# Folding by head pair for all batches at once, VW transposed by DMA, and both layer norms of the first loop on ScalarE

## The chip, the cores and the metric

The kernel runs on one core of a Trainium2 chip. The metric is the device time of one execution in microseconds (us), measured on that core. TensorE does the matmuls and transposes, VectorE (DVE), ScalarE (ACT) and GpSimd (POOL) the elementwise work, SyncE (SP) issues most of the DMAs. Each engine works off its own queue in order, and they meet at semaphores.

## What is computed

x has 4 batches of 1024 rows (positions) with 256 columns; the context has 4 x 77 rows of 256. Four residual blocks follow one another:

```
x = x + xattn0(layernorm(x), ctx)     # one head of 256, key mask, softmax over 77 keys
x = x + ffn0(layernorm(x))            # token shift, r = sigmoid(xr Wr^T), k = relu(xk Wk^T)^2, r * (k Wv^T)
x = x + xattn1(layernorm(x), ctx)     # 16 heads of 64, softmax over 77 keys
x = x + ffn1(layernorm(x))            # gate, up, down with fake quantisation, 704 wide
```

layernorm(x) is (x - mean) / sqrt(var + 1e-5) over the 256 columns. The token shift mixes each row of the normalised x with the row before it: `xr = mu_r * x + (1 - mu_r) * x_prev`, and xk alike.

For the third block the queries' projection is folded into the keys and the output projection into the values, so that the kernel needs, for every batch, G = Wq_h K_h^T (256 x 77 for each of the 16 heads, "G1") and VW = V_h Wo_h (77 x 256 for each head, "VW1", kept with the 16 x 77 = 1232 keys on partitions, in 10 chunks of 128). Each is held as two float16 parts, high and low. G1 and VW1 depend on the context alone.

## The kernel before

x lies in SBUF as 32 tiles of 128 rows (`x_sb`), 8 tiles a batch. A prologue loads the weights, transposes some of them and folds block 0. Then come two loops over the tiles and the feed-forward.

**The first loop** does blocks 0 and 1 for the 32 tiles and, beside them, the folding for block 3. It is written as `step` once for every engine; `run_steps` calls it for the steps s = -1 to 33, three times eight of them inside a hardware loop. In step s an engine works on layer norm 1 of tile s+1 (`ln1`), on the attention of tile s (`att`), on layer norm 2, its transpose and the token shift of tile s-1 (`mix`), and on the matmuls of the channel mixing and the last update of tile m = s-2 (`ffn`). Every flag of these turns off at the ends of the loop.

What each engine does in a step, in the order of its queue:

- TensorE: transposes xn1 of tile s (L1426); keys and values of one pair of heads of one batch (2 + 2 matmuls, 77 columns); scores of tile s from xT1 and G0 (77 columns); k and r of tile m; transposes xn2 of tile s-1 (L1459); the folding of the pair, G (2 matmuls, 154 columns) and VW (one or two chunks of 128 keys, 256 columns each); transposes the probabilities (L1480); v of tile m; the attention output of tile s. A float32 matmul appears in the trace as two instructions, called halves here. All matmuls are recorded at the helper's line L1374.
- VectorE: places keys and values into zero-padded tiles `KTz` and `VTz` (L1073, L1077), adds the bias to the scores (L1087), normalises xn2 of tile s-1 (L1057), statistics and aggregate of layer norm 1 (L1042, L1047) and epsilon (L1053), the softmax's maximum and reciprocal, the low half of G (L1111), normalises xn1 of tile s+1 (L1057 again), mixes (L1123, four instructions), updates x with the attention (L1129), the low half of VW (L1135), statistics of layer norm 2 of tile s, y2 of tile m (L1146), aggregate and epsilon of layer norm 2.
- ScalarE: xT1 out of PSUM (L738), relu (L743), exp (L747), tanh (L752), xT2 out of PSUM (L757), the high halves of G and VW (L766, L772), the transposed probabilities (L777).
- GpSimd: the carried column of the shift (L585), k squared (L593), the power -1/2 of layer norm 1 (L570), the shifted difference dx (L601), the power of layer norm 2 (L570), x + y2 (L608).

There are 32 (batch, pair) units, one a step from step 2 on, and G1 and VW1 are written batch by batch. Steps 0 to 2 also hold one-time work on VectorE and GpSimd (`prepare`: bounds of the weights, their maximum over partitions, the scales and the additive mask).

**The second loop** does block 3 and layer norm 4, fully written out (`step3`, s = -2 to 36). Its two norms are already normalised by ScalarE (L843, L854) with one power for both (L651) and shifts by GpSimd (L655, L658). Its tiles are transposed by DMAs that SyncE issues (L503, L508, L514). The weights of the last block are loaded by SyncE once the first loop's TensorE work is done (L457).

## Time and profile before

| | us |
|---|---|
| three runs | 647.20, 650.73, 649.98 |
| median of the runs | 649.98 |
| profiled execution, its own time | 648.28 |
| its span (first to last instruction) | 646.4 |
| granted TensorE clock, mean over the span | 0.951 of 2.4 GHz |
| TensorE busy | 546.6 (85%) |
| VectorE busy | 499.3 (77%) |
| ScalarE busy | 377.9 (58%) |
| GpSimd busy | 371.8 (58%) |

The profile's timeline gives each instruction's start and length, and in brackets how long its engine had been idle before it and which instruction's end released it. Starts are in microseconds from the start of the span. "x4" merges consecutive instructions of one form. "PEclk" is the clock granted to TensorE, 1.00 for 2.4 GHz and 0.50 for 1.2 GHz.

### The profile page before, as it was taken

How to read it: one execution, taken by the hardware profiler on the slowest of the kernel's cores; microseconds unless marked ns; L12 is line 12 of the kernel's file. 1: busy time of each engine (PE TensorE's matmuls, PEld its weight loads, DVE VectorE, ACT ScalarE, POOL GpSimd, SP SyncE). 2: the span in 40 equal slices, each digit the busy share in tenths (PEclk: the TensorE clock that was granted, in tenths of full speed). 3: DMA queues.
4: the chain of work that ended last, by engine and by line, in shares of the span. 5: the costliest groups of instructions: out<-in, count | busy, mean ns of one | idle time of the engine just before them, and what ended most of it. 6: DMA issues, size and time to landing. Idle time of an engine off the chain costs nothing.

```text
span 646.4 us, 12308 instructions
## 1 busy us (share of the span) xinstructions
PE 546.6 (85%) x3492; PEld 400.5 (62%) x3492; DVE 499.3 (77%) x1414; ACT 377.9 (58%) x992; POOL 371.8 (58%) x528
## 2 busy tenths in 40 slices
PE   3864999999999999957997899999999985689386
PEld 2643878787878778843665566767667664233164
DVE  3585887888778888846897888988989883599566
ACT  1211334333433334336798888987988873599792
POOL 2011444334443444334887899998998984499530
PEclk9956999999999999988999999999999998699789
DMA  8910000000000000041558896565675663333198
GB/s 277 348 40 0 3 1 2 0 0 0 0 0 0 0 0 2 2 134 25 108 99 137 149 167 114 113 99 99 123 116 105 100 109 63 83 82 82 36 339 276
DMA packets 134474, 55.47 MB, mean 86 GB/s; under 512 B 117214, under 2 KB 130069, under 8 KB 134421
## 3 DMA queue, kind: packets, MB, share of 16 engines
q1 hardware_dynamic: 129573, 45.36, 33.4%
q0 software_dynamic: 3744, 9.31, 4.2%
q8 instruction: 23, 0.38, 0.2%
q10 hardware_dynamic: 1104, 0.17, 0.2%
q14 instruction: 30, 0.25, 0.1%
HBM read 12.88 MB, written 4.19 MB: 26 GB/s over the span
## 4 chain that ended last, share of the span: by engine, by line
issue 26%; POOL 19%; PE 17%; DVE 15%; DMA 12%; ACT 8%; SPq 1%; DVEq 1%; POOLq 1%; ACTq 0%
PE bank L1374 16%; DMA work<-work 11%; POOL work L634 7%; DVE small L1042 3%; POOL small L570 3%; POOL work L601 3%; POOL work L625 2%; POOL small L651 2%; ACT work L901 2%; ACT work L757 1%; DVE small L1312 1%; DVE work L1057 1%; DVE work L1233 1%; DMA arena<-in_L_xattn_Wo 1%; DVE small L1201 1%
## 5 line engine op out<-in xcount | busy, mean ns | idle before, releaser
L1374 PE MATMUL bank<-arena,work 128*128 128x256 f16 (+2 forms) x1536 | 225.9, 299 | 30.2 <-DMA work<-work 30.0
L1374 PEld LDWEIGHTS bank<-arena,work 128*128 128x128 f16 x1536 | 148.7, 98 | 93.5 <-DMA work<-work 20.6
L1374 PE MATMUL bank<-work 128*128 128x256 f32 (+5 forms) x704 | 136.1, 338 | 11.4 <-POOL work L593 8.5
L570 POOL TENSOR_TENSOR small<-small 128x1 f32<-128x1 f32 x64 | 35.1, 549 | 157.6 <-DVE small L1053 157.6
L1374 PEld LDWEIGHTS bank<-work 128*128 128x128 f32 (+1 forms) x704 | 100.0, 197 | 28.6 <-issue 9.8
L634 POOL TENSOR_TENSOR work<-work 128x770 f16<-128x770 f32 x64 | 85.4, 1356 | 0.6 <-ACT work L828 0.6
L625 POOL TENSOR_TENSOR work<-work,small 128x770 f32<-128x770 f32 x64 | 79.9, 1268 | 2.7
L1201 DVE TENSOR_REDUCE small<-bank 128x5 f32<-128x385 f32 (+1 forms) x96 | 55.0, 573 | 16.8 <-PE bank L1374 16.7
L811 ACT ACTIVATE work<-bank,small 128x77 f32<-128x77 f32 x160 | 64.1, 414 | 1.1
L1042 DVE BATCH_NORM_STATS2 small<-x_sb 128x6 f32<-128x256 f32 (+1 forms) x128 | 51.0, 416 | 1.4 <-ACT arena L717 0.4
L743 ACT ACTIVATE work<-bank 128x256 f32<-128x256 f32 x32 | 12.3, 384 | 63.1 <-PE bank L1374 63.1
L1374 PE MATMUL bank<-work,arena 128*128 128x154 f32 (+3 forms) x272 | 47.8, 302 | 0.6 <-ACT work L717 0.6
L820 ACT ACTIVATE work<-work,small 128x385 f32<-128x385 f32 x64 | 41.6, 649 | 11.4 <-DVE work L1211 11.0
L828 ACT ACTIVATE work<-work 128x770 f16<-128x770 f32 x64 | 45.9, 717 | 2.7 <-POOL work L625 2.6
L1211 DVE TENSOR_TENSOR work<-bank,small 128x385 f32<-128x385 f32 x64 | 38.4, 600 | 6.8 <-DVE small L1201 0.5
L651 POOL TENSOR_TENSOR small<-small 128x2 f32<-128x2 f32 (+1 forms) x37 | 24.9, 673 | 30.3 <-DVE small L1258 20.4
L1374 PEld LDWEIGHTS bank<-work,arena 128*128 128x128 f32 x272 | 40.4, 201 | 2.9 <-issue 1.2
L1111 DVE SCALAR_TENSOR_TENSOR arena<-bank,small,arena 128x308 f32 (+1 forms) x32 | 17.2, 539 | 31.7 <-ACT arena L766 31.7
L1219 DVE TENSOR_REDUCE small<-work 128x5 f32<-128x385 f32 x64 | 37.7, 590 | 2.4 <-ACT work L820 2.2
L1057 DVE TENSOR_SCALAR work<-x_sb,small 128x256 f32 (+1 forms) x64 | 32.9, 514 | 5.7 <-POOL small L570 2.1
L738 ACT ACTIVATE work<-bank 128x256 f32<-128x256 f32 x32 | 12.3, 385 | 42.3 <-PE bank L1426 42.3
L1123 DVE SCALAR_TENSOR_TENSOR work<-work,small 128x128 f32<-128x128 f32 x128 | 36.3, 348 | 0.0
(166 smaller groups left out, 1061.8 us busy)
## 6 DMA issues: line engine op xcount, KB each, us to landing
work<-work POOLq DMA_DIRECT2D x16, 384.0 KB, 4.6
x_sb<-in_x SPq DMA_DIRECT2D x4, 1024.0 KB, 12.0
out_x<-x_sb SPq DMA_DIRECT2D x8, 512.0 KB, 5.4
work<-work POOLq DMA_DIRECT2D x7, 256.0 KB, 2.3
work<-work SPq DMA_TRANSPOSE x104, 3.4
xn<-xn POOLq DMA_DIRECT2D x3, 384.0 KB, 3.3
arena<-in_L_xattn_Wk SPq DMA_DIRECT2D x1, 1024.0 KB, 9.4
arena<-in_L_xattn_Wq SPq DMA_DIRECT2D x1, 1024.0 KB, 11.0
```

The lines of the kernel that those rows point to most:

```text
L570: nc.gpsimd.tensor_tensor(rs, ve, neghalf, ALU.pow).then_inc(n[tag + "_rstd"], 1)
L625: nc.gpsimd.tensor_tensor(part, part, rec3s[:, h0:h0 + nh].unsqueeze(2).to_broadcast([P, nh, L]), ALU.mult).then_inc(n["probs3_ready"], 1)
L634: nc.gpsimd.tensor_tensor(P16[i % 2][:, 1, cols_], es[i % 2][:, cols_], P16[i % 2][:, 0, cols_], ALU.subtract).then_inc(n["P16_ready"], 1)
L651: nc.gpsimd.tensor_tensor(rs34[:, ln], ve34[:, ln], neghalf.to_broadcast([P, ln.stop - ln.start]), ALU.pow)\
L811: last = nc.scalar.activation(es[s % 2][:, h * L:(h + 1) * L], banks[3 * (s % 2)][:, h * L:(h + 1) * L], ACT.Exp, scale=unscale[:, 0:1], b ...
L820: nc.scalar.activation(part, part, ACT.Exp, scale=unscale[:, 0:1]).then_inc(n["exp3_done"], 1)
L828: nc.scalar.activation(P16[i % 2][:, 0, cols_], es[i % 2][:, cols_], ACT.Copy).then_inc(n["P16_high"], 1)
L1042: v.bn_stats(st, tile(i)).then_inc(n[tag + "_stats"], 1)
L1057: v.tensor_scalar(dst, tile(i), mv[:, 0:1], rs, ALU.subtract, ALU.mult).then_inc(n[ready], 1)
L1201: v.tensor_reduce(mx3[:, h0:h0 + nh] if q else nmx, banks[3 * (s % 2) + q][:, 0:nh * L] .rearrange("p (h k) -> p h k", h=nh), AX.X, ALU.ma ...
L1211: v.tensor_tensor(es[s % 2][:, h0 * L:(h0 + nh) * L].rearrange("p (h k) -> p h k", h=nh), banks[3 * (s % 2) + q][:, 0:nh * L].rearrange("p ...
L1374: return nc.tensor.matmul(o_, l, r, start=start, stop=stop)
```

## The change

The change rewrites the first loop, on every engine, and the seam to the second.

- **Folding.** Keys and values are made for one pair of heads and all four batches at once: two matmuls of 308 columns (4 x 77) in each of the first two of four steps (`kv_of`). ScalarE copies them to `K1` and `V1`. A fold unit (`fold_of`, one a step, 32 in all) makes G or VW of one pair for one half of the 256 model columns, two matmuls of 308 columns, each on the 64 rows of one head. The zero-padded tiles are gone.
- **VW by DMA.** VW comes out transposed (model columns on partitions). ScalarE writes the high and VectorE the low part into a ring of four stages, cut at the chunks of 128 keys (`key_pieces`), and SyncE transposes each stage into VW1 by two DMAs, 20 in all (`transpose_vw`). The last four stand behind the loads of the last block's weights and ahead of the second loop's first transpose. TensorE waits for all of VW1 before tile 0's output in the second loop (`all_vw_landed`).
- **Norms.** VectorE makes statistics of layer norm 1 for tile s+2 and layer norm 2 for tile s side by side and adds epsilon to both in one instruction; GpSimd takes one power for both and makes two shifts, -mean x rstd; ScalarE normalises both, with scale and bias, from x.
- **Form.** The hardware loop is gone: `steps1` writes out the steps -2 to 34.

The core of the diff:

```diff
+        def kv_of(u):
+            if 0 <= u < U_LAST and u % 4 < 2:
+                return "KV"[u % 4], u // 4
+            return None, 0
+        def fold_of(u):
+            if not 1 <= u <= U_LAST:
+                return None, 0, 0
+            return (("W", u // 4 - 1, 1), ("G", u // 4, 0), ("G", u // 4, 1), ("W", u // 4, 0))[u % 4]
...
 @block.sync
-            sp.wait_ge(n1["kv_pair_done"], NP * B)
-            sp.wait_ge(n1["g_pair_done"], NP * B)
+            for j in range(LAST_PAIR[0]):
+                transpose_vw(j)
+            sp.wait_ge(n1["kv_done"], ALL_KV)
+            sp.wait_ge(n1["fold_done"], LAST_G)
...
+            for j in LAST_PAIR:
+                transpose_vw(j)
...
 @block.gpsimd, step
-                if ln1:
-                    rstd(n, "ln1", s + 1, ve1, rs1)
-                if att:
-                    rstd(n, "ln2", s, ve2, rs2)
+                    pool.wait_ge(n["ln12_var_eps"], s + 2)
+                    nc.gpsimd.tensor_tensor(rs12[:, ln], ve12[:, ln], neghalf.to_broadcast(...), ALU.pow)
+                    if is_tile(j):
+                        nc.gpsimd.tensor_scalar(nm12[:, 1:2], mv2[:, 0:1], rs12[:, 1:2], -1.0, ALU.mult, ALU.mult)
+                    if is_tile(s + 1):
+                        nc.gpsimd.tensor_scalar(nm12[:, 0:1], mv1[:, 0:1], rs12[:, 0:1], -1.0, ALU.mult, ALU.mult)
...
 @block.scalar, step
+                if is_tile(j):
+                    act.wait_ge(n["ln2_shift"], j + 1)
+                    nc.scalar.activation(xn2, tile(j), ACT.Identity, scale=rs12[:, 1:2], bias=nm12[:, 1:2])
                 if is_tile(s):
                     act.wait_ge(n["xn1_transposed"], s + 1)
                     nc.scalar.activation(xT1..., banks[0][:, 0:D], ACT.Copy)
+                if is_tile(s + 1):
+                    act.wait_ge(n["ln1_shift"], s + 2)
+                    nc.scalar.activation(xn1, tile(s + 1), ACT.Identity, scale=rs12[:, 0:1], bias=nm12[:, 0:1])
...
 @block.tensor, step
-                    for w, o_ in ((Wk1s, 0), (Wv1s, L)):
-                        for c in range(NC):
-                            last = mm(banks[5][:, o_:o_ + L], w[:, c, pp * P:(pp + 1) * P],
-                                      cT[:, c, bass.ds(pb * L, L)], c == 0, c == NC - 1)
+                    for c in range(NC):
+                        last = mm(banks[7][:, 0:BL], w[:, c, p * P:(p + 1) * P], cT[:, c, :], c == 0, c == NC - 1)
...
+                    for e in range(2):
+                        rows = slice(e * DH, (e + 1) * DH)
+                        last = mm(banks[5 + e][:, 0:BL], w[rows, p, c * P:(c + 1) * P], keys[rows, :], True, True)
```

How the rows of the queues move, at the three places that the prediction speaks of. In brackets stands what an instruction waits for.

ScalarE, one step in the middle of the first loop, before (xT1 leaves PSUM at L738, xT2 at L757; the folds' high halves are L766 and L772):

```order
L738 ACTIVATE work<-bank 128x256 [waits xn1_transposed]
L743 ACTIVATE work<-bank 128x256 [waits k_squared,k_done]
L747 ACTIVATE work,small<-work,small 128x77 [waits max0_ready]
L752 ACTIVATE work<-bank 128x256 [waits y2_ready,r_done]
L757 ACTIVATE work<-bank 128x2x128 [waits xT2_carried,xn2_transposed]
L766 ISA [waits g_pair_done]
L766 ACTIVATE arena<-bank,small 128x2x154
L772 ISA [waits vw_done]
L772 ACTIVATE arena<-bank,small 128x512
L777 ACTIVATE work<-bank 77x128 [waits probs0_transposed]
```

The same engine and place after:

```order
L789 ACTIVATE work<-x_sb,small 128x256 [waits xn2_transposed,ln2_shift]
L794 ACTIVATE work<-bank 128x256 [waits xn1_transposed]
L800 ACTIVATE work<-x_sb,small 128x256 [waits ln1_shift]
L807 ACTIVATE work<-bank 128x308 [waits fold_done,kv_done]
L812 ACTIVATE work,small<-work,small 128x77 [waits max0_ready]
L816 ACTIVATE work<-bank 128x256 [waits k_squared,k_done]
L821 ACTIVATE work<-bank 128x256 [waits y2_ready,r_done]
L826 ACTIVATE work<-bank 128x2x128 [waits xT2_carried,xn2_transposed]
L830 ACTIVATE work<-bank 77x128 [waits probs0_transposed]
L842 ACTIVATE arena<-bank,small 128x4x77 [waits fold_done]
L842 ACTIVATE arena<-bank,small 128x4x77
```

The two normalisations (L789, L800) and the copy of keys or values (L807) have come in, the first of them ahead of the copy of xT1 (L794); relu has moved behind exp and the folds' high halves to the end.

VectorE, from the mixing to the end of the step, before (L1042 statistics, L1047 aggregate, L1053 epsilon, L1146 y2):

```order
L1123 SCALAR_TENSOR_TENSOR work<-work,small 128x128 [waits r_done,shift_diff]
L1123 SCALAR_TENSOR_TENSOR work<-work,small 128x128 x3
L1129 SCALAR_TENSOR_TENSOR x_sb<-bank,small,x_sb 128x256 [waits rec0_ready,attn0_done]
L1135 ISA [waits vw_high_placed]
L1135 SCALAR_TENSOR_TENSOR arena<-bank,small,arena 128x256
L1042 BN_STATS small<-x_sb 128x6 [waits x_after_attn0]
L1146 SCALAR_TENSOR_TENSOR work<-work,bank 128x256 [waits x_after_ffn0,v_done,tanh_ready]
L1047 BN_AGGR small<-small 128x2 [waits ln2_stats]
L1053 TENSOR_SCALAR small<-small 128x1 [waits ln2_rstd,ln2_moments]
```

The same place after:

```order
L1156 SCALAR_TENSOR_TENSOR work<-work,small 128x128 [waits r_done,shift_diff]
L1156 SCALAR_TENSOR_TENSOR work<-work,small 128x128 x3
L1162 SCALAR_TENSOR_TENSOR x_sb<-bank,small,x_sb 128x256 [waits rec0_ready,attn0_done]
L1109 BN_STATS small<-x_sb 128x6
L1109 BN_STATS small<-x_sb 128x6 [waits x_after_attn0]
L1114 BN_AGGR small<-small 128x2 [waits ln1_shift,ln1_stats]
L1114 BN_AGGR small<-small 128x2 [waits ln2_shift,ln2_stats]
L1184 TENSOR_SCALAR small<-small 128x2 [waits ln12_rstd,ln2_moments,ln1_moments]
L1189 SCALAR_TENSOR_TENSOR work<-work,bank 128x256 [waits x_after_ffn0,v_done,tanh_ready]
```

The low part of VW has left this place, layer norm 1's statistics and aggregate have come to it, and y2 has moved behind epsilon.

TensorE, one step, after (L1462 transposes xn1, the 308-column matmuls are keys or values and the fold, L1499 transposes xn2, L1504 the probabilities):

```order
L1462 MATMUL bank<-ident,work 128x128 [waits scores0_biased,xn1_ready]
L1462 MATMUL bank<-ident,work 128x128
L1413 MATMUL bank<-work,xn 128x308 [waits kv_placed]
L1413 MATMUL bank<-work,xn 128x308
L1413 MATMUL bank<-work 128x77 [waits xT1_ready]
L1413 MATMUL bank<-work 128x77
L1413 MATMUL bank<-work 128x128 [waits relu_ready,mixed_ready]
L1413 MATMUL bank<-work 128x128 x3
L1413 MATMUL bank<-work 128x256 [waits y2_ready,tanh_ready]
L1413 MATMUL bank<-work 128x256
L1499 MATMUL bank<-ident,work 128x128 [waits xT2_ready,xn2_ready]
L1499 MATMUL bank<-ident,work 128x128
```

Scores, k, r and the transpose of xn2 stand in the order of before (there L1426, L1374, L1459); between the transpose of xn1 and the scores stand two matmuls of 308 columns in half of the steps, where four of 77 stood in each.

## Rows read from the trace of the kernel before

**Rows 1.** Table of stretches: us, busy by engine, PEclk, DMA share, GB/s.

```profile
60.00:270.00 210.00, 198.54 (x1247) 166.29 (x1248) 169.73 (x605) 80.83 (x256) 89.01 (x175) 0.99 0.00 1
```

**Rows 2.** Timeline of VectorE: layer norm 2's epsilon, tiles 2 and 31.

```profile
65.27 0.15 DVE L1053 TENSOR_SCALAR small<-small 128x1 f32<-128x1 f32 x1
...
274.64 0.15 DVE L1053 TENSOR_SCALAR small<-small 128x1 f32<-128x1 f32 x1
```

**Rows 3.** Timeline: first scores, then one step: start, length, engine, idle before.

```profile
32.45 0.38 ACT L738 ACTIVATE work<-bank 128x256 f32<-128x256 f32 x1 [2.72 <-PE bank L1426]
32.89 0.67 PE L1374 MATMUL bank<-work 128*128 128x77 f32 x4 [0.56 <-ACT work L738]
...
150.00 0.69 PE L1374 MATMUL bank<-work 77*128 x2
150.73 0.48 DVE L1129 SCALAR_TENSOR_TENSOR x_sb<-bank,small,x_sb 128x256 f32 x1 [0.17 <-PE bank L1374]
151.60 2.41 PE L1374 MATMUL bank<-work 128*128 x16
152.66 0.15 DVE L1053 TENSOR_SCALAR small<-small 128x1 f32<-128x1 f32 x1
152.89 0.55 POOL L570 TENSOR_TENSOR small<-small 128x1 f32<-128x1 f32 x1 [4.08 <-DVE small L1053]
153.55 0.64 DVE L1057 TENSOR_SCALAR work<-x_sb,small 128x256 f32 x1
154.25 0.44 PE L1459 MATMUL bank<-ident,work 128*128 128x128 f32 x2 [0.23 <-DVE work L1057]
155.05 1.03 PE L1374 MATMUL bank<-xn 128*128 128x256 f32 x4
155.32 0.37 ACT L757 ACTIVATE work<-bank 128x256 f32<-128x256 f32 x1
155.83 0.61 POOL L601 TENSOR_TENSOR work<-work 128x256 f32<-128x256 f32 x1 [0.17 <-ACT work L757]
157.06 1.14 DVE L1123 SCALAR_TENSOR_TENSOR work<-work,small 128x128 f32<-128x128 f32 x4
158.11 0.48 DVE L1129 SCALAR_TENSOR_TENSOR x_sb<-bank,small,x_sb 128x256 f32 x1
158.51 0.48 DVE L1135 SCALAR_TENSOR_TENSOR arena<-bank,small,arena 128x256 f32 x1
158.90 0.42 DVE L1042 BATCH_NORM_STATS2 small<-x_sb 128x6 f32 x1
159.77 0.15 DVE L1053 TENSOR_SCALAR small<-small 128x1 f32<-128x1 f32 x1
```

**Rows 4.** Second loop: group of the two-column power; timeline of shift and normalisation.

```profile
L651 POOL TENSOR_TENSOR small<-small 128x2 f32<-128x2 f32 x27 | 19.3, 716 | 15.7 <-DVE small L1258 15.7
...
287.67 0.26 POOL L655 TENSOR_SCALAR small<-small 128x1 f32<-128x1 f32 x1
288.04 0.60 ACT L843 ACTIVATE work<-x_sb,small 128x256 f32<-128x256 f32 x1 [3.92 <-POOL small L655]
```

**Rows 5.** Timeline of GpSimd after its maximum over partitions.

```profile
59.99 0.60 POOL L593 TENSOR_TENSOR work<-work 128x256 f32<-128x256 f32 x1 [6.88 <-issue]
```

**Rows 6.** Second loop: timeline, then table of stretches (columns as in rows 1).

```profile
292.25 1.12 PE L1374 MATMUL bank<-arena,work 128*128 128x385 f16 x3 [8.00 <-DMA work<-work]
304.64 1.15 PE L1374 MATMUL bank<-arena,work 128*128 128x385 f16 x6 [2.64 <-DMA work<-work]
309.24 1.41 SPq L514 DMA_TRANSPOSE work<-work  x1
...
286.00:289.00 3.00, 0.00 (x0) 0.00 (x0) 0.74 (x4) 0.93 (x2) 1.10 (x4) 0.61 1.11 327
296.00:300.00 4.00, 4.00 (x22) 2.12 (x21) 3.04 (x7) 2.62 (x12) 0.81 (x2) 0.89 0.16 33
301.00:308.00 7.00, 4.36 (x26) 2.25 (x24) 5.92 (x16) 6.01 (x19) 6.28 (x8) 1.00 0.22 43
```

More of the change, by code:

```diff
@@ L731, in _, with step @@
             prologue_done(act)
-            def step(s, t, ln1, att, mix, ffn, pb, pp):
-                n, j, m = n1, s - 1, s - 2
-                if att:
+            def step(s):
+                n, j, m, u = n1, s - 1, s - 2, s - 1
+                if is_tile(j):
+                    act.wait_ge(n["ln2_shift"], j + 1)
+                    wait(act, n["xn2_transposed"], j)
+                    nc.scalar.activation(xn2, tile(j), ACT.Identity, scale=rs12[:, 1:2], bias=nm12[:, 1:2])\
+                        .then_inc(n["xn2_ready"], 1)
+                if is_tile(s):
                     act.wait_ge(n["xn1_transposed"], s + 1)
@@ L781, in integer_weights @@
+            steps1(step)
             def integer_weights(k):
@@ L906, in _ @@
             v = nc.vector
-            h = n0["halves_made"]
-            for e in range(2):
-                v.memset(halves[e * P // 2:(e + 1) * P // 2, e:e + 1], 1.0).then_inc(h, 1)
-                v.memset(halves[e * P // 2:(e + 1) * P // 2, 1 - e:2 - e], 0.0).then_inc(h, 1)
             dve.wait_ge(n0["biases_loaded"], 80)
@@ new lines, in low_parts @@
+                def low_parts(u):
+                    kind, p, c = fold_of(u)
+                    for e in range(2 if kind else 0):
+                        h = 2 * p + e
+                        dve.wait_ge(n["fold_high"], 2 * (folds(u) - 1) + e + 1)
+                        bank = banks[5 + e][:, 0:BL].rearrange("p (b k) -> p b k", b=B)
+                        if kind == "G":
+                            at_ = (slice(None), slice(None), c, slice(h * L, (h + 1) * L))
+                            last = v.scalar_tensor_tensor(G1[1][at_], bank, scales[:, 0:1], G1[0][at_], ALU.mult, ALU.subtract)
+                        else:
+                            for cj, a0, a1, b0, b1 in key_pieces(h):
+                                last = v.scalar_tensor_tensor(stage[:, cj % RING, 1, :, c, a0:a1], bank[:, :, b0:b1],
+                                                              scales[:, 1:2], stage[:, cj % RING, 0, :, c, a0:a1],
+                                                              ALU.mult, ALU.subtract)
+                        last.then_inc(n["fold_low"], 1)
@@ L1114, in step @@
-                if ln1:
-                    wait(dve, n["xn1_transposed"], s + 1)
-                    normalise(n, "ln1", s + 1, mv1, rs1, xn1, "xn1_ready")
-                if mix:
+                prepare(s, "pieces")
+                if is_tile(j):
                     dve.wait_ge(n["shift_diff"], j + 1)
@@ L1414, in _, with step @@
             prologue_done(pe)
-            def step(s, t, ln1, att, mix, ffn, pb, pp):
-                n, j, m = n1, s - 1, s - 2
-                if isinstance(s, int) and s == 2:
-                    pe.wait_ge(n0["w_key1_loaded"], 16)
-                    pe.wait_ge(n0["w_attn1_loaded"], 32)
-                if att:
+            def step(s):
+                n, j, m, u = n1, s - 1, s - 2, s - 1
+                if is_tile(s):
                     pe.wait_ge(n["xn1_ready"], s + 1)
@@ L1454, in step @@
                     last.then_inc(n["r_done"], 1)
-                if mix:
+                if is_tile(j):
                     pe.wait_ge(n["xn2_ready"], j + 1)
@@ L1480, in step @@
                     nc.tensor.transpose(banks[4][0:L, 0:P], t0e, ident[:, :]).then_inc(n["probs0_transposed"], 1)
-                if ffn:
+                kind, p, c = fold_of(u)
+                if kind:
+                    wait(pe, n["fold_low"], 2 * (folds(u) - 1))
+                    pe.wait_ge(n["kv_placed"], 2 * p + 1 if kind == "G" else 2 * p + 2)
+                    w, keys = (WqT1, K1) if kind == "G" else (Wo1s, V1)
+                    for e in range(2):
+                        rows = slice(e * DH, (e + 1) * DH)
+                        last = mm(banks[5 + e][:, 0:BL], w[rows, p, c * P:(c + 1) * P], keys[rows, :], True, True)
+                    last.then_inc(n["fold_done"], 1)
+                if is_tile(m):
                     pe.wait_ge(n["k_squared"], m + 1)
```

329 lines of the change are left out of this document (160 added, 169 removed).

## The prediction

> **What bounds the kernel now.** I began with the table of stretches. In the first loop (60 to 270 us) TensorE is busy for 198.5 of 210 us at a granted clock of 0.99, so at first sight TensorE is the bound [rows 1]. The change touches this loop and the seams on both sides of it; the second loop and the feed-forward keep their code, so their time is taken as it is.
>
> A busy share doesn't say what a step costs, so I then read the timeline for a mark that comes once a step: VectorE's addition of epsilon to the variance of layer norm 2 (L1053), the last thing that a tile needs before its rstd. It stands at 65.27 us for tile 2 and at 274.64 us for tile 31 [rows 2]: 29 steps in 209.4 us, **7.22 us a step**.
>
> Third, the timeline of one step [rows 3]. Followed from mark to mark it is a ring. Epsilon for tile s-1 at 152.66; the power on GpSimd 152.89; VectorE normalises 153.55; TensorE transposes xn2 at 154.25. ScalarE copies it at 155.32, GpSimd makes the shifted difference at 155.83, VectorE mixes from 157.06, updates x with the attention of tile s at 158.11, takes the statistics at 158.90, and reaches the next epsilon at 159.77. The ring takes 7.11 us: 1.59 to the transpose, 3.86 from there to the update of x, 1.66 on to epsilon. While the first 1.59 us pass, TensorE runs its 16 matmul halves of scores, k and r (from 151.60, row of x16), and the transpose waits only 0.23 us behind them. So before, two things are level: TensorE's queue and this ring. It matters that ScalarE isn't in the first stretch of the ring: it has copied xT1 before, and the scores wait for nobody.
>
> **TensorE's work.** Four 128x256 halves take 1.03 us with a tail near 0.17, so 0.21 us each or 0.84 ns a column, by the row at 155.05 [rows 3]. Out of a step go 8 halves of 77 columns (about 0.11 each like the 77-column ones in the x16 row, 0.9), 4 of 154 (0.5) and 4.25 of 256 on average (0.9): 2.3 us. In come 4 halves of 308 columns for the fold (1.03) and the same in half of the steps for keys or values (0.51 on average): 1.54 us. TensorE's load falls by some 0.75 us a step, from about 6.3 to 5.55. If TensorE alone set the step, that would be 24 us saved.
>
> In the trace the halves of one form follow each other at the price of their columns [rows 3]; nothing in it shows two matmuls in the array at once. The Trainium skill ("TensorE: Matmul & The Clock Gate", section "Why this matters for your kernels") says that matmuls on different row groups run concurrently, which the two 64-row halves of a fold would fit; by that rule 0.5 us more would leave TensorE's queue, and the ring below would be 8.85 instead of 9.0 us, 4 us less in all. No row of this case shows it and the sum doesn't use it.
>
> **VectorE, ScalarE, GpSimd.** VectorE loses both normalisations (0.4 to 0.64 each, 153.55), the two placements of keys and values and one epsilon; ScalarE gains two Identity passes of 0.60 [rows 4] and comes to some 4.5 to 5 us a step, GpSimd keeps about its 3.1 us, with one power of 0.72 for both norms instead of two of 0.55, and two shifts of 0.26 [rows 3, 4]. None of them is full, and their loads cost nothing by themselves. The pieces of VW by head, some of 25 or 52 columns, are short work at places where ScalarE and VectorE wait anyway.
>
> **The ring after.** What decides is an order: ScalarE's step now begins with xn2 of tile s-1, which waits for the shift of layer norm 2, and only behind it stands the copy of xT1 of tile s, which the scores need. TensorE's queue has scores, k and r ahead of the transpose of xn2. So the piece of TensorE's queue that ran beside the norm before now comes after it:
> - epsilon to power 0.23 [rows 3], power for two columns 0.72, shift 0.26 and its handoff to ScalarE 0.11, from the second loop, where the same instructions stand [rows 4], and as much for the handoff from power to shift: 1.43;
> - xn2 on ScalarE 0.60, less some 0.1 of overlap with the next: 0.5; the copy of xT1 0.38 with its handoff 0.06 (the first scores started 0.44 after the copy at 32.45) [rows 3, 4]: scores start 2.38 after epsilon;
> - scores, k and r: 16 halves, 2.41 less the tail: the transpose starts 2.25 later, at 4.63 (before: 1.59);
> - from the transpose to the update of x: two transposes and the one of the probabilities 0.33, fold 1.03, v 0.85, attention to update 0.73 (150.00 to 150.73) [rows 3] make 2.94; the other way round, ScalarE's copy 0.48 after (the 0.44 of the transposes and a handoff), to the difference 0.51, to the mix 0.75, mix to update 1.05, makes 2.79 and is level with it (before: 3.86);
> - update to epsilon: 1.66, less the slot of the low half of VW (0.39, 158.51 to 158.90), less y2, which lies between statistics and epsilon (some 0.32 of these 0.87), plus a second statistic in its place (0.34) and a second aggregate (0.14) [rows 3]: 1.43.
>
> Sum 4.63 + 2.94 + 1.43 = **9.0 us a step** against 7.22. What TensorE gains is then idle time: from the end of its attention matmuls to the next scores it has only two transposes and, in half of the steps, keys or values, so it pauses about 3.7 us in a step without keys or values and 2.7 us in one with them.
>
> **The seams.** Ahead of the loop: GpSimd is held by the maximum over partitions until 59.99 [rows 5]. Before, only k2 of tile 0 waited for that; after, step 2's power, xn2 and scores do, and VectorE's search for the scales, which lay beside it, comes after the scores. Epsilon of tile 2 I put 5 us later (65.27 to about 70). Behind it: after the last epsilon no scores stand before the transpose, and the ring's tail is short: 17.6 us from 274.64 to the first matmul of the second loop at 292.25 [rows 2, 6], less 2, plus 2 for four more DMA transposes that SyncE's queue has ahead of the first of the second loop (1.4 us of issue each by the row at 309.24, 5.6 in all, of which the 3.6 us that the first norm of the second loop takes anyway hide most; the weight loads have gone earlier). Nothing on balance. The other 16 DMA transposes of VW land while the DMA engines are idle (share 0.00 [rows 1]) and nobody waits for them before the second loop.
>
> With the clock at full: 29 x (9.0 - 7.2) = 52, plus 5: the profiled execution's 648.3 us (span 646.4) becomes 705. The median of the runs is 650.0, 1.7 above, inside this estimate's error.
>
> **The clock.** A pause of 2.64 us ahead of the matmul at 304.64 left the granted clock at 1.00 in its stretch. In the pause of 8.00 us ahead of 292.25 the clock fell from 2.4 to 1.2 GHz (0.61 over 286 to 289, so near 286.7, 2.4 us after the last matmul) and rose only near 296.9 (0.89 over 296 to 300), 4.6 us after work had begun again [rows 6]. Pauses of 3.7 us lie between these. I take it that the clock falls in about every second step, 15 times, and that each time 4.6 us of TensorE's work at 1.2 GHz cost 2.3 us, all of it on the ring, since scores, k, r, fold and v follow one another there: 34 us. **Forecast: 705 + 34, about 738 us**, slower.
>
> The Trainium skill (same page, section "Why this matters for your kernels") warns against idle gaps between bursts of matmuls because the clock is gated back. On the rows above the trace agrees for the long pause and shows no fall for 2.64 us.
>
> **Rivals.**
> (a) The clock holds through the pauses: 705 us, range 690 to 718. For it: 2.64 us did no harm, and half of the pauses are near that. Chance 0.22.
> (b) It falls in nearly every step: 705 + 29 x 2.3 = 772. For it: with the fall 2.4 us after the last matmul, even the pauses of 2.7 would do. Chance 0.13.
> (c) Faster: ScalarE's queue doesn't hold the scores up, because the shift is there before TensorE has transposed xn1. That needs epsilon some 2 us ahead of the attention matmul of its own step, or another way by which xT1 comes out early; then the ring is 1.43 + 0.60 + 0.06 to the transpose plus 2.94 and 1.43, 6.5 us, and with 29 x 0.7 saved and the seam's 5 lost the kernel takes 633 us. Against it: the statistics read x after the attention of the same tile, and the queue is strictly in order in every row here. Chance 0.08.
> (d) About no change: the ring closes at 7.2, if its parts overlap more than their rows do here. Chance 0.03. (e) The remaining 0.04: slower for another reason, such as instructions that arrive late now that all 37 steps are written out; the second loop, also written out, shows no such stall.
>
> **Chances and range.** Forecast (fall in a third to two thirds of the steps, 722 to 758) 0.50. Half a per cent, 3.3 us, is about what a measurement of this kernel tells from no change. Faster 0.08, same 0.03, slower 0.89. The range 692 to 776 leaves out (c), (d) and the edges of (a) and (b).
>
> **What would show it.** In the changed profile: ScalarE's longest wait is for GpSimd's shift, ahead of xn2; TensorE's wait for ScalarE's xT1 copy appears ahead of the scores, near 3 us a step; the transposes of xn2 wait for nobody; epsilon comes each 9 us or, with the clock at 0.5 in patches, each 10 to 11; TensorE's busy time at full clock is smaller, its share of the loop near 60%. If the transposes still wait for the norm and the scores don't wait for ScalarE, the ring as I drew it is wrong and (c) is right.

## The result and the profile after

| | before | after |
|---|---|---|
| median of the runs, us | 649.39 (647.2 to 650.73) | 757.58 (755.97 to 758.21) |
| span of the profiled execution, us | 646.4 | 754.0 |
| granted TensorE clock, mean | 0.951 | 0.877 |

The changed kernel is slower: ratio 1.167, with an interval of 1.163 to 1.171. Each kernel below was run beside the kernel before, and its ratio is to those runs, whose medians lie between 648.01 and 649.39 us. An interval is one of 95%. The forecast was 738 us with a range of 692 to 776.

From the page of the kernel after:

```profile
PEclk9856787888788878887897999999999999889969
...
L1413 PE MATMUL bank<-work 128*128 128x256 f32 (+3 forms) x704 | 179.4, 422 | 110.1 <-ACT work L794 107.7
...
L789 ACT ACTIVATE work<-x_sb,small 128x256 f32<-128x256 f32 x32 | 19.2, 601 | 120.7 <-POOL small L628 120.7
```

The clock row is at 7 or 8 tenths in the slices of the first loop. The costliest idle time of TensorE (110.1 us) ends with the copy of xT1 (L794), and ScalarE itself idles 120.7 us ahead of xn2 (L789), for GpSimd's shift. The list of waits of the kernel after, 80 to 360 us (in total, times, longest), says the same of the loop:

```profile
ACT work L789 <- POOL small L628: 88.8, 26, 4.1
...
PE bank L1413 <- ACT work L794: 82.3, 26, 4.3
```

82.3 us in 26 waits are 3.2 us a step, once in each step. The table of stretches of the same kernel shows the loop, which answers to [rows 1], and single microseconds of one step:

```profile
80.00:360.00 280.00, 197.70 (x861) 151.75 (x858) 122.32 (x431) 110.44 (x314) 84.15 (x183) 0.82 0.08 14
...
205.00:206.00 1.00, 1.00 (x11) 1.00 (x11) 0.47 (x2) 0.19 (x2) 0.00 (x0) 1.00 0.00 0
206.00:207.00 1.00, 1.00 (x6) 0.88 (x5) 0.16 (x1) 0.82 (x3) 0.09 (x1) 0.57 0.08 16
207.00:208.00 1.00, 1.00 (x4) 0.65 (x3) 0.00 (x0) 0.00 (x0) 0.52 (x1) 0.50 0.00 0
...
209.00:210.00 1.00, 1.00 (x5) 0.38 (x4) 0.24 (x1) 0.19 (x2) 0.61 (x1) 0.72 0.00 0
```

TensorE is idle until 204.74, works again at 2.4 GHz, falls to 1.2 GHz near 206.1 in the middle of its matmuls, and is back near 209.6. The clock's changes in the trace show one such fall in each of the 29 steps between the epsilons of tiles 2 and 31. In 24 steps it stays down for 3.4 us, and the steps take 10.3 to 11.1 us. In the other five it stays down for 6.8 us, and they take 11.5 to 12.0. The five long stretches begin before the pause is over. One of them, whose pause ends at 192.77:

```profile
192.00:193.00 1.00, 0.23 (x1) 0.23 (x2) 0.09 (x1) 1.00 (x3) 0.87 (x3) 0.75 0.10 20
...
199.00:200.00 1.00, 1.00 (x5) 0.64 (x4) 0.95 (x4) 0.57 (x2) 0.01 (x1) 0.84 0.00 0
```

Here the clock is low from 192.5 to 199.3.

The timeline of the kernel after: epsilon of tile 2, the step that answers to [rows 3], epsilon of tile 31 and the seam, which answers to [rows 6]:

```profile
72.07 0.17 DVE L1184 TENSOR_SCALAR small<-small 128x2 f32<-128x2 f32 x1
...
202.47 0.17 DVE L1184 TENSOR_SCALAR small<-small 128x2 f32<-128x2 f32 x1
...
203.82 0.60 ACT L789 ACTIVATE work<-x_sb,small 128x256 f32<-128x256 f32 x1 [3.47 <-POOL small L628]
...
204.32 0.36 ACT L794 ACTIVATE work<-bank 128x256 f32<-128x256 f32 x1
...
204.74 3.38 PE L1413 MATMUL bank<-work 128*128 128x77 f32 x16 [3.65 <-ACT work L794]
...
207.91 0.63 PE L1499 MATMUL bank<-ident,work 128*128 128x128 f32 x2
...
211.42 0.48 DVE L1162 SCALAR_TENSOR_TENSOR x_sb<-bank,small,x_sb 128x256 f32<-128x256 f32 x1 [0.52 <-PE bank L1413]
...
212.98 0.17 DVE L1184 TENSOR_SCALAR small<-small 128x2 f32<-128x2 f32 x1
...
384.27 0.15 DVE L1184 TENSOR_SCALAR small<-small 128x1 f32<-128x1 f32 x1
...
402.10 2.09 PE L1413 MATMUL bank<-arena,work 128*128 128x385 f16 x6 [9.34 <-DMA work<-work]
```

The 107.6 us between the spans lie here:

| part | before [rows 2, 6] | after | difference |
|---|---|---|---|
| up to epsilon of tile 2 | 65.27 | 72.07 | +6.8 |
| 29 steps to epsilon of tile 31 | 209.37 (7.22 each) | 312.20 (10.77 each) | +102.8 |
| to the second loop's first matmul | 17.61 | 17.83 | +0.2 |
| the rest | 354.15 | 351.9 | -2.2 |

### The profile page after: what moved, and what is told of

Read it like the earlier page. It is cut to its first block, busy times and chain, and to the rows that moved or that the text cites. A ratio compares the mean times of both kernels' runs of the same rounds, so it can differ in the third digit from the quotient of the medians.

```text
span 754.0 us, 11171 instructions
## 1 busy us (share of the span) xinstructions
PE 567.8 (75%) x3164; PEld 401.0 (53%) x3164; DVE 458.9 (61%) x1270; ACT 421.7 (56%) x1090; POOL 377.0 (50%) x561
## 4 chain that ended last, share of the span: by engine, by line
PE 32%; POOL 19%; DVE 19%; ACT 10%; issue 9%; DMA 8%; SPq 1%; DVEq 1%; POOLq 0%; ACTq 0%
PE bank L1413 30%; DMA work<-work 8%; POOL work L685 7%; DVE small L1109 3%; POOL work L676 3%; POOL small L624 3%; ACT work L974 2%; DVE small L1351 2%; DVE x_sb L1162 2%; POOL small L702 2%; ACT work L789 2%; DVE work L1156 2%; ACT work L794 1%; DVE small L1114 1%; DVE small L1240 1%
## 5 line engine op out<-in xcount | busy, mean ns | idle before, releaser
L1413 PE MATMUL bank<-work 128*128 128x256 f32 (+3 forms) x704 | 179.4, 422 | 110.1 <-ACT work L794 107.7
L1413 PEld LDWEIGHTS bank<-work 128*128 128x128 f32 (+1 forms) x704 | 136.3, 259 | 148.0 <-ACT work L794 120.3
L624 POOL TENSOR_TENSOR small<-small 128x2 f32<-128x2 f32 (+1 forms) x34 | 23.4, 687 | 139.9 <-DVE small L1184 131.4
L789 ACT ACTIVATE work<-x_sb,small 128x256 f32<-128x256 f32 x32 | 19.2, 601 | 120.7 <-POOL small L628 120.7
L652 POOL TENSOR_TENSOR work<-work 128x256 f32<-128x256 f32 x32 | 19.6, 614 | 87.7 <-ACT work L816 87.7
L1109 DVE BATCH_NORM_STATS2 small<-x_sb 128x6 f32<-128x256 f32 x128 | 48.4, 415 | 1.6 <-ACT arena L768 0.4
L1142 DVE TENSOR_TENSOR work<-bank,work 128x77 f32<-128x77 f32 x32 | 7.7, 240 | 66.0 <-PE bank L1413 66.0
L658 POOL TENSOR_TENSOR work<-work 128x256 f32<-128x256 f32 x32 | 19.8, 620 | 45.8 <-ACT work L826 45.7
L702 POOL TENSOR_TENSOR small<-small 128x2 f32<-128x2 f32 (+1 forms) x37 | 24.9, 674 | 31.1 <-DVE small L1297 18.0
L1413 PE MATMUL bank<-work,wgT 128*128 128x512 bf16 x96 | 29.4, 389 | 5.8 <-DMA work<-work 5.8
L1413 PE MATMUL bank<-mask,ones 128*128 128x385 bf16 (+1 forms) x96 | 33.3, 347 | 0.0
```

What stands on the lines that cost most here:

```text
L624: nc.gpsimd.tensor_tensor(rs12[:, ln], ve12[:, ln], neghalf.to_broadcast([P, ln.stop - ln.start]), ALU.pow)\
L702: nc.gpsimd.tensor_tensor(rs34[:, ln], ve34[:, ln], neghalf.to_broadcast([P, ln.stop - ln.start]), ALU.pow)\
L1109: v.bn_stats(st, tile(i)).then_inc(n[tag + "_stats"], 1)
L1413: return nc.tensor.matmul(o_, l, r, start=start, stop=stop)
```

## The experiments

My theory: two things make up the whole loss. The first is ScalarE's order (xn2, which waits for the shift, ahead of the copy of xT1), which stretches the ring to 9 us. The second is the pause that this gives TensorE, in which its clock is lost. The rivals: the other edits (the fold, the norms on ScalarE, the DMA transposes) cost a good part; or the clock costs little by itself. (The ring is the chain of waits from one epsilon to the next, as the prediction walks it.)

### e1_xt1_first: only the order undone

```diff
 @block.scalar, step
-                if is_tile(j): ... nc.scalar.activation(xn2, ...)
                 if is_tile(s): ... nc.scalar.activation(xT1..., banks[0][:, 0:D], ACT.Copy)
+                if is_tile(j): ... nc.scalar.activation(xn2, ...)
```

> The changed kernel with one edit: in ScalarE's step the copy of xT1 stands ahead of xn2. My theory (the order holds scores, k and r behind the norm): the ring falls from 10.8 us a step measured (9.0 at full clock) to epsilon to xn2 1.35, xn2 0.60 and handoff 0.06, to the update of x 2.94, to epsilon 1.5, about 6.5 us; TensorE's pauses stay under 2 us and the granted clock near 1.00 in the loop; the whole kernel takes 630 to 645 us, below the kernel before. Rival 1 (the work added to ScalarE and GpSimd or the pieces of VW are the cost, not the order): no more than 20 us are won, above 735 us. Rival 2 (the clock alone is the cost): it would stay low whatever the order, above 700 us.

Measured: 647.79 us (645.79 to 652.17), ratio to before 1.0005, interval 0.9975 to 1.0034. Swapping two instructions takes back 110 us. Timeline of this kernel, one step (xn2 is L794 here, xT1 L789):

```profile
203.32 0.17 DVE L1184 TENSOR_SCALAR small<-small 128x2 f32<-128x2 f32 x1
...
204.67 0.60 ACT L794 ACTIVATE work<-x_sb,small 128x256 f32<-128x256 f32 x1 [2.32 <-POOL small L628]
...
205.32 0.44 PE L1499 MATMUL bank<-ident,work 128*128 128x128 f32 x2
...
206.73 0.79 PE L1413 MATMUL bank<-work,arena 64*128 64x308 f32 x4
...
206.84 0.38 ACT L826 ACTIVATE work<-bank 128x256 f32<-128x256 f32 x1
...
207.45 1.56 PE L1413 MATMUL bank<-work 128*128 128x256 f32 x6
...
209.07 0.48 DVE L1162 SCALAR_TENSOR_TENSOR x_sb<-bank,small,x_sb 128x256 f32<-128x256 f32 x1
...
210.63 0.17 DVE L1184 TENSOR_SCALAR small<-small 128x2 f32<-128x2 f32 x1
```

Against the kernel after, the direction was right. The size was not, and the time is level with the kernel before, not below it. The step is 7.31 here and 7.15 on average, not the 6.5 that I had for it. Epsilon to transpose is 2.00 as worked out, but from the transpose to the update of x it takes 3.75 (3.57 on average) instead of 2.94. ScalarE copies xT2 (L826) only at 206.84, 1.52 us after the transposes began: xn1, exp, relu and tanh stand ahead of it, in this step the copy of keys or values too. Relu is late by the same queue, and with it GpSimd's k squared, behind which the shifted difference starts at 207.37. So the rest of the change gains nothing in this order: one queue is still too full at one place.

### e2_gap_filled: the pause filled with idle matmuls

An idle matmul is one whose result nobody reads. There are 5 in a step with keys or values and 7 in one without.

```diff
 @block.tensor, step, ahead of the scores (FILL = 5)
+                if is_tile(m) and is_tile(s):
+                    for _ in range(FILL if kind else FILL + 2):
+                        mm(banks[1][:, 256:512], ident[:, :], WkT[:, 0, :], True, True)
```

> The changed kernel with idle matmuls added on TensorE between the transposes of xn1 and the scores: 5 (with keys or values) or 7 (without) matmuls of 128x256 in float32 whose result nobody reads, 2.1 or 3.0 us, inside the pause of about 3.7 us that the trace shows there. Their output is additional; nothing is left out. My theory (ring 9.0 us at full clock, the rest of the 10.8 is the clock): the clock stays at 1.00 in the loop, epsilon comes every 9.0 to 9.3 us and the kernel takes 700 to 715 us although TensorE does more. Rival (the extra over 9.0 are handoffs that I priced too low, the clock is a symptom): the step stays at 10.5 or more and the time at 755 or above.

Measured: 704.31 us (702.34 to 704.91), ratio 1.086, interval 1.082 to 1.090. This is the kernel after plus work that nobody needs, and it is 53 us faster than without. Its table of stretches, over most of the loop:

```profile
80.00:340.00 260.00, 241.50 (x1300) 189.69 (x1298) 136.35 (x481) 119.21 (x349) 94.73 (x204) 1.00 0.12 25
```

Its timeline, from one epsilon to the next:

```profile
205.82 0.17 DVE L1185 TENSOR_SCALAR small<-small 128x2 f32<-128x2 f32 x1
...
208.09 2.47 PE L1414 MATMUL bank<-work 128*128 128x77 f32 x16 [0.45 <-ACT work L795]
...
210.40 0.38 PE L1503 MATMUL bank<-ident,work 128*128 128x128 f32 x2
...
214.71 0.17 DVE L1185 TENSOR_SCALAR small<-small 128x2 f32<-128x2 f32 x1
```

The clock is 1.00 and the step 8.89: the scores start 2.27 after epsilon and the transpose 4.58, where 2.38 and 4.63 were forecast. So the ring of 9.0 us is nearly as drawn, and the clock is 53 us of the 108.

### e3_before_held and e6_before_held_filled: the same order in the kernel before

```diff
 e3: the kernel before, @block.scalar, step, ahead of the copy of xT1
+                if mix and att:
+                    act.wait_ge(n["ln2_rstd"], j + 1)
 e6: e3, and in @block.tensor, step, ahead of the scores
+                if ffn and att:
+                    for _ in range(4):
+                        mm(banks[1][:, 256:512], ident[:, :], WkT[:, 0, :], True, True)
```

> The kernel before with one wait added: ScalarE's copy of xT1 waits for GpSimd's rstd of layer norm 2 of the tile before, which is the hold that the change brings in. Nothing else is changed. My theory: the ring becomes epsilon to power 0.23, power 0.55, handoff 0.08, copy and handoff 0.44, scores, k and r 2.25, then 3.86 to the update of x and 1.66 to epsilon, 9.1 us a step against 7.22, so 29 x 1.85 = 54 us more: about 700 us, more if TensorE's pauses of some 2.4 us let the clock fall. Rival (the order matters only together with the other parts of the change): under 665 us.

> The kernel before with the hold of the run before (ScalarE's copy of xT1 waits for the rstd of layer norm 2), and with 4 idle matmuls of 128x256 ahead of the scores, 1.7 us in a pause of 2.3. Their output is additional; nothing is left out. The held kernel without them took 763 us, where I had expected 700, with the clock at 0.81 in the loop. My theory: the 63 us are the clock alone; filled, the clock is 1.00, the step 9.0 us and the kernel takes 698 to 710 us. Rival (the hold costs more than the ring that I drew, whatever the clock): above 730 us.

Measured: e3 762.79 us (760.88 to 766.47), ratio 1.178, interval 1.172 to 1.184; e6 707.89 us (706.93 to 710.59), ratio 1.092, interval 1.089 to 1.095. One wait put into the kernel before, with none of the change's other edits, costs 115 us against its own runs of the kernel before, somewhat more than the whole change; the idle matmuls take 55 of these back. I had expected e3 at about 700, and more only if pauses of some 2.4 us let the clock fall. Its table of stretches shows that they do, in one microsecond of a step and over 280 us of the loop:

```profile
206.00:207.00 1.00, 1.00 (x7) 1.00 (x7) 0.27 (x2) 0.00 (x0) 0.00 (x0) 0.60 0.00 0
...
80.00:360.00 280.00, 220.43 (x1082) 189.57 (x1083) 143.28 (x531) 76.31 (x226) 76.53 (x153) 0.81 0.00 0
```

The clock falls in 27 of the 28 steps between 82 and 390 us, where the pauses ahead of the scores are 1.9 to 2.6 us long. The timeline shows the one ahead of the fall above:

```profile
205.18 0.39 ACT L740 ACTIVATE work<-bank 128x256 f32<-128x256 f32 x1 [3.70 <-POOL small L570]
205.76 4.12 PE L1376 MATMUL bank<-work 128*128 x16 [2.37 <-ACT work L740]
```

### e4_queues_reordered and e10_scalar_only: e1 with ScalarE's queue in the order of need

```diff
 e4: e1_xt1_first, ScalarE's step; the blocks stand in this order, unchanged in themselves
-    xT1, xn2, xn1, K1/V1, exp, relu, tanh, xT2, eT0, folds' high parts
+    xT1, exp, relu, xn2, tanh, xT2, xn1, K1/V1, eT0, folds' high parts
 e4: VectorE's step
-                low_parts(s - 2)
                 if is_tile(s): ... v.tensor_tensor(t0, ...); v.tensor_reduce(nmax0, ...)
+                low_parts(s - 2)
 e10: e4 with low_parts(s - 2) ahead again
```

> On top of the kernel with xT1 first: ScalarE's queue becomes xT1, exp, relu, xn2, tanh, xT2, xn1, keys or values, and so on, and VectorE's low parts move behind the softmax's maximum. The run with xT1 first showed a step of 7.1 us at a clock of 1.00, of which 3.75 us lie between the transpose of xn2 and the update of x; there the copy of xT2 stood behind xn1, exp, relu and tanh, and the transpose of the probabilities waited 0.7 us for exp. My theory: the step is set by these queues; it falls to 6.4 to 6.6 us and the kernel to 625 to 635 us. Rival (the step of 7.1 us is TensorE's own work plus its handoffs): stays within 643 to 650 us.

> e4_queues_reordered with VectorE's low parts back at the step's start: only ScalarE's queue is reordered against e1_xt1_first. Theory: the low parts (0.98 us) hold the softmax's maximum, exp waits for it, and xn2 and relu now stand behind exp, so xn2 comes up to 1 us later than in e4: step near 7.4, 29 x 0.75 us above e4, 655, range 645 to 662. Rival: ScalarE's order is what made e4 faster and the low parts don't matter: 633 to 638.

Measured: e4 632.98 us (630.65 to 635.81), ratio 0.977, interval 0.974 to 0.979, so faster than both kernels; e10 661.77 us (660.05 to 664.5), ratio 1.021, interval 1.019 to 1.024. Timeline of e4 (xn2 is L802, xT2 L813):

```profile
198.31 0.17 DVE L1184 TENSOR_SCALAR small<-small 128x2 f32<-128x2 f32 x1
...
200.60 0.44 PE L1499 MATMUL bank<-ident,work 128*128 128x128 f32 x2 [0.47 <-ACT work L802]
...
201.07 0.38 ACT L813 ACTIVATE work<-bank 128x256 f32<-128x256 f32 x1 [0.26 <-PE bank L1499]
...
203.40 0.48 DVE L1162 SCALAR_TENSOR_TENSOR x_sb<-bank,small,x_sb 128x256 f32<-128x256 f32 x1
...
204.96 0.17 DVE L1184 TENSOR_SCALAR small<-small 128x2 f32<-128x2 f32 x1
```

xT2 is copied 0.47 us after the transposes begin, and from the transposes to the update it takes 2.80 us; the ring is 2.29 + 2.80 + 1.56 = 6.65. That is close to the ring of 6.5 that the forecast's rival (c) had drawn. e10 shows that the two moves hang together: with exp ahead of xn2 on ScalarE, whatever delays the softmax's maximum on VectorE (the low parts, 0.98 us) delays xn2. Of e10's transposes the timeline says:

```profile
205.00 0.36 ACT L794 ACTIVATE work<-work,small 128x77 f32<-128x77 f32 x1 [3.12 <-DVE small L1144]
...
206.27 0.44 PE L1499 MATMUL bank<-ident,work 128*128 128x128 f32 x2 [1.56 <-ACT work L802]
```

The same ScalarE order with the low parts ahead is 29 us slower than with them behind, and 14 us slower than e1. So with the low parts ahead, ScalarE's new order is the worse of the two, and only both moves together gain. No run has the low parts behind in e1's ScalarE order, so what that move does alone is not shown.

### e5_norms_on_vector: the norms back on VectorE

e1 without the shifts; VectorE normalises xn2 behind the softmax's maximum and xn1 ahead of the mixing.

> The kernel with xT1 first, but both norms normalised by VectorE from mean and rstd again (xn2 behind the softmax's maximum, xn1 behind the reciprocal), and no shifts on GpSimd: the folding and the DMA transposes alone. My theory: epsilon to xn2 1.15 instead of 1.35, a wait behind VectorE's low parts and maximum of up to 1 us, ScalarE's queue 1.1 us shorter ahead of xT2, one more VectorE instruction of 0.4 ahead of the mixing: a step of 6.8 to 7.2 us and 635 to 650 us. Rival (moving the norms to ScalarE is what costs, by more than 0.5 us a step): 630 us or less.

Measured: 636.91 us (634.8 to 638.49), ratio 0.982, interval 0.979 to 0.985. Against e1 the norms on ScalarE cost 11 us. With them gone xT2 is copied 0.54 us after the transposes begin, and from the transposes to the update of x it takes 2.84 us on average against 3.57 in e1. So the change's third edit, the norms, loses time in e1's order of queues. With the queues reordered the kernel with the norms on ScalarE (e4, 632.98) is at least as fast as the one without (e8 below, 636.43).

### e7_fold_all_rows: are the two 64-row matmuls of a fold at once in the array?

e1, and each fold matmul uses all 128 rows (`w[:, p, ...]`, `keys[:, :]`) in place of one head's 64. It sums both heads where one is wanted, so it leaves out the separation of heads; only its time is read.

> The kernel with xT1 first, but each matmul of a fold takes all 128 rows of weights and keys (both heads summed) instead of the 64 rows of one head, so G1 and VW1 hold other values; the work is otherwise the same. With 64 rows the four halves of 308 columns took 0.72 us from the first to the next instruction, the full-row ones of keys or values 1.04. Theory (the two 64-row matmuls partly run at once because they use different rows of the array): here the four take 1.03 us, v starts 0.3 us later, and the kernel takes 648 + 29 x 0.3 = 654 to 658 us, if the matmuls are level with the mixing at the update of x. Rival (a 64-row matmul is simply shorter, or the time is hidden): 0.72 us stays, or the kernel stays at 648.

Measured: 651.63 us (648.64 to 655.37), ratio 1.004, interval 1.002 to 1.007. That is 3.8 us above e1, half of what was expected; the intervals of the two ratios overlap, so the end times alone don't tell them apart. The step does: 7.27 us on average against 7.15. The local effect is plain in its timeline, beside the 206.73 and 207.45 rows of e1 above:

```profile
210.26 1.21 PE L1413 MATMUL bank<-work,arena 128*128 128x308 f32 x4
211.30 1.46 PE L1413 MATMUL bank<-work 128*128 128x256 f32 x6
```

Four halves of 308 columns take 1.04 us on all rows and 0.72 on 64 and 64 rows. That alone could also mean that a half on 64 rows is shorter. TensorE's timeline, cut off less than 0.1 us after the fold's start, decides it, e1 first, then e7:

```profile
206.73 0.53 PE L1413 MATMUL bank<-work,arena 64*128 64x308 f32 x2
...
210.26 0.43 PE L1413 MATMUL bank<-work,arena 128*128 128x308 f32 x1
```

On 64 rows two halves have started by then, in the trace 7 ns apart, and the other two start together 0.36 us later; on all rows only one has. So two halves are in the array at once, though the trace doesn't say which two. Of the 0.32 us saved the step shows only 0.12: in e1 VectorE goes straight from the mixing, which waits for GpSimd's shifted difference, to the update of x, so the matmuls have slack there.

### e8_both, e9_k_first, e11_fold_last, e12_one_norm_each: can the gains be added?

```diff
 e8: e5, ScalarE: xT1, exp, relu, tanh, xT2, K1/V1, eT0, ...; VectorE: low_parts(s - 2) behind xn2
 e9: e8, TensorE: k, scores, r in place of scores, k, r; ScalarE: relu ahead of exp
 e11: e9, TensorE: the fold behind v and the attention in place of ahead of them
 e12: e11, xn1 on ScalarE behind xT2, with its shift on GpSimd
```

> The kernel with both norms back on VectorE (e5), now with ScalarE's queue in the order xT1, exp, relu, tanh, xT2, keys or values, and with VectorE's low parts of the folds behind xn2. In the run with the norms on VectorE xn2 came 0.85 us after the power had ended, since the low parts, the bias and the maximum stood ahead of it, and the transpose came 0.44 us after TensorE's sixteen halves. Theory (the ring, order by order): xn2 is ready before the sixteen halves end, TensorE never waits for it, and a step is TensorE's own chain: transposes of xn1 0.38, wait for the copy of xT1 0.47, halves 2.72, transposes 0.44, probabilities 0.27, fold 0.72, v and attention 1.2: 6.2 us. 636.9 less 29 x 0.4 = 625, range 617 to 630. Rival (orders don't add up: what e4 gained came from the same slack as e5's gain): 633 or more, no better than e4.

> The same as e8_both, and TensorE takes the eight halves of k ahead of the scores, so that they run while ScalarE copies xT1; relu stands ahead of exp on ScalarE. Theory: the 0.47 us in which TensorE waits for the copy of xT1 goes, and the ring (epsilon to transpose 1.5, to update 2.8, to epsilon 1.56) is next at 5.9 us: 9 us less than e8_both, about 613 to 617, range 607 to 622. Rival: the softmax, which now starts 1 us later, becomes late for the transpose of the probabilities, and the time is that of e8_both or worse.

> e9_k_first with one move: TensorE's two 64-row fold matmuls stand behind v and the attention instead of ahead of them. In e9 the fold waited 0.34 us for VectorE's low parts and stood, with its 0.72 us, between the transpose of xn2 and the update of x, which came 3.2 us after the transpose. Theory (the fold is on the ring): v starts 1.0 us earlier, the mixing (2.9 us after the transpose) is next, update to epsilon 1.55, epsilon to transpose 1.85: step 6.3 instead of 6.7, 29 x 0.35 = 10 us less than e9: 625, range 618 to 630. Rival (the ring is held by something that all of e4, e5, e8 and e9 share, since all have steps of 6.6 to 6.75): 633 to 638.

> e11_fold_last with xn1 normalised by ScalarE behind the copy of xT2, with its shift on GpSimd; xn2 stays on VectorE. VectorE's work falls by 0.4 to 0.65 us a step, and the shifted difference no longer runs beside a 256-column normalisation (0.69 beside it, 0.61 alone). Theory (VectorE's queue is what holds the mixing and low parts): 3 to 6 us less than e11, 620, range 613 to 627. Rival (VectorE has slack, the shift on GpSimd only delays x + y2 and k squared): as e11 or up to 5 us more.

| kernel | median us | ratio, interval |
|---|---|---|
| e8 | 636.43 (634.37 to 637.85) | 0.981, 0.978 to 0.983 |
| e9 | 635.25 (634.71 to 638.21) | 0.980, 0.978 to 0.983 |
| e11 | 632.34 (628.66 to 633.31) | 0.973, 0.969 to 0.976 |
| e12 | 635.77 (635.13 to 636.81) | 0.980, 0.976 to 0.983 |

e8 and e9 came out at their rivals' times: e4's gain and e5's don't add up. In e8 the transpose comes 1.87 us after epsilon on average, where e5 has 2.35, but the update of x comes 3.26 after the transpose, where e5 has 2.84. In e9 TensorE no longer waits for xT1, but the step is 6.76 us on average, no shorter than e5's 6.75. Timeline of e9:

```profile
202.10 1.10 PE L1403 MATMUL bank<-work 128*128 128x256 f32 x4 [0.80 <-DVE work L1179]
...
203.23 0.44 PE L1490 MATMUL bank<-ident,work 128*128 128x128 f32 x2
...
204.12 0.79 PE L1403 MATMUL bank<-work,arena 64*128 64x308 f32 x4 [0.34 <-DVE arena L1113]
...
206.44 0.48 DVE L1152 SCALAR_TENSOR_TENSOR x_sb<-bank,small,x_sb 128x256 f32<-128x256 f32 x1 [0.35 <-PE bank L1403]
```

Epsilon to transpose has shrunk to 1.85, but transpose to update has grown to 3.21: the fold stands in between and waits for VectorE's low parts, which had been moved behind xn2. In half of the steps, as here, TensorE also waits 0.8 us ahead of r, for VectorE's y2 (L1179). So the softmax, which the rival of e9 blamed, is not what holds it. e11 moves the fold away, and the steps without keys or values come down to 6.18.

The steps with keys or values stay at 6.7 to 6.8, and epsilon of tile 2 comes 2 us later than in e9, so e11 gains 3 us where 10 were expected. In two such steps (185.53 to 199.17) TensorE is busy for 12.8 of 13.6 us, so there its own work nearly fills the step. e11's time is that of e4, within the intervals. e12, expected to gain, loses 3 us; why is open.

## Why the prediction was right, and where it was off

- **The ring of 9.0 us** held. In e2, at full clock, it takes 4.58 to the transpose (4.63 forecast), 2.74 from there to the update (2.94) and 1.56 on (1.43), 8.88 in all, and 8.9 on average over 29 steps. The 2.94 had the fold at 1.03, and it takes 0.72.
- **The pause** held: 3.65 us ahead of the scores in the step shown, a step without keys or values (3.7 forecast), and 2.61 in most steps with them (2.7).
- **The seams** held nearly: +6.8 ahead of the loop (5 forecast), +0.2 behind it (0). With the order undone (e1) epsilon of tile 2 comes at 67.42, so 4.7 of the 6.8 us come from the same order.
- **The clock** is the step that was mis-sized: 34 us forecast, 53 by e2 against after. I had taken 15 falls of 2.3 us. There is one in every step, which is rival (b)'s case with its chance of 0.13, and one costs 53 / 29 = 1.8 us. The price was too high because the 4.6 us of work at 1.2 GHz were read behind a single pause of 8.00 us; in the loop the clock is low for 3.4 us in most steps. Rival (b) has the count right and the price too high, hence 772. The two errors partly cancelled, which is how 738 came within 20 us of 757.6. That the measured time even lies inside the 722 to 758 that stood for falls in a third to two thirds of the steps is luck, since the clock fell in all of them.
- What led to 15 was that I took one harmless pause of 2.64 us in [rows 6] as a bound for all. The kernel after loses its clock behind the pauses of 2.61 us too, and e3 behind ones of 1.9 to 2.6.
- **The sum** with the measured sizes: 29 x (8.9 - 7.22) = 49 for the ring, 53 for the clock, 7 for the seams, -2 for the rest: 107 of the 107.6 us.
- **TensorE's saving** of 0.75 us a step is real and worth nothing here. TensorE is busy for 6.8 us of a step before [rows 1] and for 6.1 in e1, and e1 is level with before, with TensorE idle for 28 of 200 us in its loop:

```profile
80.00:280.00 200.00, 171.84 (x918) 122.11 (x917) 126.45 (x459) 108.82 (x332) 89.59 (x195) 1.00 0.16 33
```

- **Rival (c)** named the right mechanism for e1, but its 633 us left out that xT2's copy stands behind the rest of ScalarE's queue. The 2.94 us were taken from after's order, where the long stretch of scores, k and r lets ScalarE finish first. With the copy of xT1 ahead, that cover is gone. e4, with the queues put right, measures 632.98. That this is the rival's 633 is chance: its ring is 6.67 us on average where the rival had 6.5, and the 5 us that the rival lost ahead of the loop are not lost (epsilon of tile 2 at 65.18, before 65.27).
- **The rule on row groups** (the Trainium skill, "TensorE: Matmul & The Clock Gate", section "Why this matters for your kernels") was left out of the sum since no row then showed it. The traces of e1 and e7 agree, with two float32 halves on 64 rows starting 7 ns apart and 0.72 us against 1.04, so 0.3 us are saved where that sentence gave 0.5.

## What to carry to other kernels

Walk the ring from one mark to the same mark of the next step, through the queues, before counting the work that an edit saves: here one instruction that waits, put ahead of one that TensorE needs, cost 110 us, while 0.75 us less TensorE work a step gained nothing. A pause that the edit gives TensorE can cost twice, once as time and once as clock, and one harmless pause elsewhere doesn't show that the next one is harmless. When two moves each gain on their own, check whether they free the same piece of the ring before adding them, and test a move of a queue together with the moves that feed it.

## What the runs showed of the hardware

- In a loop whose steps hold one pause of 1.9 to 2.6 us (e3) the clock went to 1.2 GHz in 27 of 28 steps, while 2.64 us in the second loop of the kernel before left it at 1.00 [rows 6], and so did 2.96 us ahead of a matmul at 346.15 there (1.00 over 342 to 350). So the length of a single pause alone doesn't decide; what does is left open. Nor does the fall have a fixed place: near 206 us, in both e3 and after, TensorE was busy again, but over the loop of after the falls lie between 1.3 us before the end of the pause and 1.4 us behind it. Idle matmuls in the pause kept the clock up and gained 53 and 55 us.
- Of two float32 matmuls of 308 columns, each on its own 64 rows of the array, the four halves start in pairs, 7 ns apart, and take 0.72 us together (e1). On all rows the four halves follow one another and take 1.04 (e7).
- VectorE's normalisation of 128 x 256 takes twice as long while GpSimd adds. Timeline of e8:

```profile
203.49 0.73 POOL L629 TENSOR_TENSOR x_sb<-x_sb,work 128x256 f32<-128x256 f32 x1
203.57 0.80 DVE L1129 TENSOR_SCALAR work<-x_sb,small 128x256 f32<-128x256 f32 x1
...
205.25 0.39 DVE L1139 TENSOR_SCALAR work<-x_sb,small 128x256 f32<-128x256 f32 x1
```

The first normalisation (L1129, xn2) takes 0.80 us and ends 0.15 us after GpSimd's addition; the second (L1139, xn1) takes 0.39. In e5 xn2 came later, beside nothing, and took 0.41. The Trainium skill ("SBUF — State Buffer", section "Who interferes with whom") says that when a VectorE instruction in a two-port mode meets one of GpSimd, the one that issues first has the ports and the other blocks until it is done. The trace agrees in that the addition started first and the normalisation ends only behind it, though 0.15 us behind is less than the 0.4 that it takes by itself. Which mode it ran in no run here shows. So moving xn2 earlier in e8 made it longer, and the low parts behind it, for which the fold waits, 0.4 us later.
